# A two-layer graph network on one core: row statistics, odd-node counts and a weights' factor reordered in the prologue

## The diff under test

In the prologue, and nowhere else:

- **Statistics.** VectorE takes `bn_stats` of all 50 blocks, part by part; there is no `bn_aggr`. `join_stats` computes all means and variances at once from the halves' means and sums of squares. `row_sums`, `row_squares` and `square` on ScalarE go.
- **Odd nodes.** `search_odd` moves to ScalarE: for each chunk one activation Sign(2 * threshold + 1 - 2 * candidate) with an accumulator, the sum of signs being twice the count less 130. Three semaphores `odd0` to `odd2`; steps 0 to 2 ahead of chunk 0, steps 3, 4, 5 behind its units 5, 10, 15.
- **Factor.** The bound becomes one root of a weighted sum of squares (weights, embedding, bias), which three products on TensorE add up in PSUM; the broadcast and `weight_bounds` go, and with them two operations of `scale_weights`. The reciprocal and the weights' product now stand behind the first `search_runs`, the embedding's part (`scale_embedding`) behind the first `unpack`, both ahead of the first onehots. `split_bias` stands ahead of the first `search_runs`.
- **Candidates** lie in the first table's buffer instead of the second half of `ring`.
- **Order.** `load_x` 1 is issued right behind `load_x` 0. Onehots wait only for the first two turned copies (`mch_keys`), the last operation of batch 0 for the other three. `scale_rows` stands behind batch 1 of chunk 1 instead of batch 0. ScalarE takes its root behind unit 4 of chunk 1 (`ROOT_UNIT`), then five rows behind each of units 4 to 9. `rows_vector` 3 and 4 both stand behind batch 2; the low halves and TensorE's slices come one batch later, and three slices of the product lie behind the last window instead of two.

The diff, cut to its core:

```diff
@@ -54,17 +54,20 @@
+TBATCHES = BLOCKS // TBATCH
...
+ON_ACT_UNITS = ON_ACT * TBATCH // ROWS_UNIT
...
+ROOT_UNIT = 4
...
@@ -252,13 +252,12 @@
-        emb_sb, at = carve(early, at, TYPES, D)
-        sq, at = carve(early, at, D)
-        gtmp, at = carve(early, at, D)
+        sq, at = carve(early, at, 3, D)
...
+        cand, at = carve(early.bitcast(I32), at, CHUNKS, CAND)
...
@@ -367,8 +366,6 @@
-            sp.dma_start(emb_sb.rearrange("p t f -> p (t f)"), emb.rearrange("t f -> (t f)").partition_broadcast(128))\
-              .then_inc(sem("emb_rows_in"), 16)
...
@@ -446,7 +443,8 @@
-            gp.iota(thr1[:, :], [[WIN, CHUNKS]], base=1, channel_multiplier=BLOCKS, allow_small_or_imprecise_dtypes=True)
+            gp.iota(thr_odd[:, :], [[2 * WIN, CHUNKS]], base=1, channel_multiplier=2 * BLOCKS,
+                    allow_small_or_imprecise_dtypes=True)
...
@@ -587,16 +577,18 @@
         def vector_prepare(v, ch):
...
+            v.memset(least[:, :], 2e-35).then_inc(sem("least"), 1)
...
-            v.wait_ge(sem("weights_in"), 96)
-            v.tensor_tensor(sq[:, :], wm_sb[:, :], wm_sb[:, :], ALU.mult).then_inc(sem("squares"), 1)
+            weight_squares(v, ch)
+            split_bias(v, ch)
...
-            split_bias(v, ch)
-            row_stats(v, ch, 0)
+            scale_weights(v, ch)
+            row_stats(v, ch, 0, 0, XB)
...
+            row_stats(v, ch, 1, 0, XB)
...
-            weight_bounds(v, ch)
+            scale_embedding(v, ch)
...
         def split_bias(v, ch):
...
@@ -615,39 +607,44 @@
+        def weight_squares(v, ch):
...
+            v.wait_ge(sem("weights_in"), 96)
+            k = 3.0 / 32768 ** 2
+            v.scalar_tensor_tensor(sq[:, 0, :], wm_sb[:, :], k * 130.0, wm_sb[:, :], ALU.mult, ALU.mult)
+            v.scalar_tensor_tensor(sq[0:TYPES, 1, :], embs[:, :], k, embs[:, :], ALU.mult, ALU.mult)
+            v.scalar_tensor_tensor(sq[0:1, 2, :], bm_sb[0:1, :], k, bm_sb[0:1, :], ALU.mult, ALU.mult)\
+             .then_inc(sem("squares"), 1)
...
+        def row_stats(v, ch, k, a, b):
...
+            for n in range(k * XB + a, k * XB + b):
+                ch.did(v.bn_stats(xst[P, n, :], x_sb[P, n, :]))
...
+        def join_stats(v, ch):
...
+            ch.wait()
+            ch.did(v.tensor_tensor(xsum[P, :], xst[P, :, 1], xst[P, :, 4], ALU.add))
+            ch.did(v.tensor_tensor(xdif[P, :], xst[P, :, 1], xst[P, :, 4], ALU.subtract))
+            ch.did(v.tensor_tensor(xvar[P, :], xst[P, :, 2], xst[P, :, 5], ALU.add))
+            ch.wait(but=1)
+            ch.did(v.scalar_tensor_tensor(xdif[P, :], xdif[P, :], D / 4.0, xdif[P, :], ALU.mult, ALU.mult))
+            ch.did(v.tensor_scalar(nmean[P, :], xsum[P, :], -0.5, None, ALU.mult))
+            ch.wait(but=1)
+            ch.did(v.tensor_tensor(xvar[P, :], xvar[P, :], xdif[P, :], ALU.add))
+            ch.wait()
...
         def scale_weights(v, ch):
...
+        def scale_embedding(v, ch):
...
@@ -668,16 +665,18 @@
         def scale_rows(v, ch):
...
-            ch.did(v.tensor_tensor(run1[P, :], row[P, :], cnt1[P, :], ALU.add))
+            for k in range(JUNK):
+                v.wait_ge(sem(f"odd{k}"), len(range(k, CHUNKS, JUNK)))
...
+            ch.did(v.scalar_tensor_tensor(run1[P, :], odd_sum[P, :], 0.5, row[P, :], ALU.mult, ALU.add))
...
-            ch.did(v.tensor_tensor(nodes[:, 0, :], run1[P, :], run0[P, 0:CHUNKS], ALU.subtract))
-            ch.did(v.tensor_tensor(nodes[:, 1, :], run0[P, 1:CHUNKS + 1], run1[P, :], ALU.subtract))
-            ch.did(v.tensor_reduce(flags[P, 3:4], cnt1[P, :], AX, ALU.max))
+            ch.did(v.scalar_tensor_tensor(nodes[:, 0, :], run1[P, :], CAND / 2, run0[P, 0:CHUNKS], ALU.add, ALU.subtract))
+            ch.did(v.scalar_tensor_tensor(nodes[:, 1, :], run0[P, 1:CHUNKS + 1], -CAND / 2, run1[P, :], ALU.add,
+                                          ALU.subtract))
+            ch.did(v.tensor_reduce(flags[P, 3:4], odd_sum[P, :], AX, ALU.max))
...
-            v.wait_ge(sem("var0"), BLOCKS - len(ON_DVE) * XB)
-            v.wait_ge(sem("stats0"), 2 * len(ON_DVE))
...
@@ -705,7 +704,7 @@
         def onehots(v, ch, c, b):
...
-                v.wait_ge(sem("mch"), c + 1)
+                v.wait_ge(sem("mch_keys"), c + 1)
...
@@ -727,6 +726,8 @@
+            if b == 0:
+                v.wait_ge(sem("mch"), c + 1)
...
@@ -761,34 +762,34 @@
-                            scale_weights(v, ch)
+                            search_runs(v, ch, 2)
+                            row_stats(v, ch, 2, 0, XB)
...
-                            search_runs(v, ch, 2)
+                            unpack(v, ch, 1, 2)
+                            row_stats(v, ch, 3, 0, XB)
+                            search_runs(v, ch, 3)
...
-                            unpack(v, ch, 1, 2)
+                            row_stats(v, ch, 4, 0, XB)
...
-                            search_runs(v, ch, 3)
+                            join_stats(v, ch)
...
-                            for m in range(4):
-                                search_odd(v, ch, m)
...
-                        if b == 0:
-                            search_odd(v, ch, 4)
+                        if b == 1:
...
-                            search_odd(v, ch, 5)
-                            row_stats(v, ch, XP - 1)
...
-                        if b >= 1:
-                            low_rows(v, b - 1)
-                        if b in (1, 2):
-                            rows_vector(v, ch, b + 2)
+                        if b == 2:
+                            rows_vector(v, ch, 3)
+                            rows_vector(v, ch, 4)
+                        if b >= 2:
+                            low_rows(v, b - 2)
...
+                    low_rows(v, 3)
...
@@ -887,6 +888,15 @@
+        def search_odd(act, m):
...
+            a, b = STEPS[m]
+            act.wait_ge(sem(f"cand_in{m}"), 16 * (b - a))
+            for g in range(a, b):
+                positive(act, sem(f"odd{g % JUNK}"), g // JUNK)
+                act.activation(signs[P, g % JUNK, :], cand[P, g, :], ACT.Sign, bias=thr_odd[P, g:g + 1], scale=-2.0,
+                               accum_out=odd_sum[P, g:g + 1]).then_inc(sem(f"odd{g % JUNK}"), 1)
...
         def row_keys(act, g, n):
...
@@ -902,10 +912,11 @@
+            act.activation(mch[:, par, 0, :, :], spread(psTurn[:, 0, :], [128, CHWIN, 2]), ACT.Copy)
+            yield
+            act.activation(mch[:, par, 1, :, :], spread(psTurn[:, 1, :], [128, CHWIN, 2]), ACT.Copy,
+                           bias=-float(place * WIN * BLOCKS)).then_inc(sem("mch_keys"), 1)
+            yield
...
@@ -1004,52 +1010,39 @@
+        ODD_AT = {5: 3, 10: 4, 15: 5}
...
         def scalar_main(act):
...
+            load_x(act, 1)
...
+            act.wait_ge(sem("least"), 1)
+            act.activation(gsc[:, :], psB, ACT.Sqrt, bias=least[:, :]).then_inc(sem("wm_norm"), 1)
+            search_odd(act, 0)
+            search_odd(act, 1)
...
+            search_odd(act, 2)
...
+                    if c == 1 and u == ROOT_UNIT:
+                        act.wait_ge(sem("a_square"), 1)
+                        act.activation(a0[P, :], a0[P, :], ACT.Sqrt).then_inc(sem("a_root"), 1)
+                        act.wait_ge(sem("scale0"), 1)
+                    if c == 1 and ROOT_UNIT <= u < ROOT_UNIT + ON_ACT_UNITS:
+                        at = ROWS_UNIT * (u - ROOT_UNIT)
+                        for b in range(at, at + ROWS_UNIT):
...
+                    if c == 1 and u == ROOT_UNIT + ON_ACT_UNITS:
...
+                    if c == 1 and u == ROOT_UNIT + ON_ACT_UNITS + 1:
...
@@ -1058,18 +1051,10 @@
+                    if c == 0 and u == 1:
+                        row_keys(act, 1, 2)
+                    if c == 0 and u in ODD_AT:
+                        search_odd(act, ODD_AT[u])
...
@@ -1122,7 +1107,9 @@
-            pe.matmul(psB, ones[:, :], sq[:, :], start=True, stop=True).then_inc(sem("sq_sum"), 1)
+            pe.matmul(psB, ones[:, :], sq[:, 0, :], start=True, stop=False)
+            pe.matmul(psB, ones[0:TYPES, :], sq[0:TYPES, 1, :], start=False, stop=False)
+            pe.matmul(psB, ones[0:1, :], sq[0:1, 2, :], start=False, stop=True).then_inc(sem("sq_sum"), 1)
...
         def turn_tensor(pe, g):
@@ -1207,8 +1194,8 @@
-                    if c == 1 and w % BATCH == BATCH - 1 and w >= 2 * BATCH - 1:
-                        t = w // BATCH - 1
+                    if c == 1 and w % BATCH == BATCH - 1 and w >= 3 * BATCH - 1:
+                        t = w // BATCH - 2
...
@@ -1227,8 +1214,9 @@
-                    pe.wait_ge(sem("tab0"), BLOCKS // TBATCH)
-                    product0(pe, 0, 2 * BLOCKS - 2 * TBATCH, 2 * BLOCKS)
+                    for t in (TBATCHES - 2, TBATCHES - 1):
+                        pe.wait_ge(sem("tab0"), t + 1)
+                        product0(pe, 0, 2 * TBATCH * t, 2 * TBATCH * (t + 1))
...
```

101 lines of the change are left out of this document (10 added, 91 removed).

## The computation

```
edge_index = stack([src, dst])
h = maximum(layernorm(x), 0)
# L0: deg[n] = edges that leave n; norm = clip(deg, 1)^-0.5
#     relu(segment_sum((h * norm)[src], dst)) @ W.T + b
x = x + L0(h, src, dst, W, b)
h = maximum(layernorm(x), 0)
# L1: segment_sum(h[src] @ W_msg.T + b_msg + edge_embed[type], dst), then a GRU cell
x = x + L1(h, edge_index, edge_type, ...)
```

## Baseline

| | |
|---|---|
| median of 3 runs | 956.79 us |
| the profiled execution | 956.22 us |
| its span, first to last instruction | 953.0 us |
| TensorE busy | 844.3 us (89%) |
| VectorE busy | 787.6 us (83%) |
| ScalarE busy | 516.1 us (54%) |
| GpSimd busy | 80.8 us (8%) |
| mean granted TensorE clock | 0.996 |

### One profiled run, no edit

How to read it: one execution, slowest core, us unless ns; L and a number is a source line. 1 busy time by engine, 2 the same in 40 slices (tenths; PEclk the granted TensorE clock), 3 DMA queues, 4 the chain that set the end, 5 groups by cost and what they waited for, 6 DMA issues and landing times.

```text
span 953.0 us, 21174 instructions
## 1 busy us (share of the span) xinstructions
PE 844.3 (89%) x8958; PEld 753.1 (79%) x8958; DVE 787.6 (83%) x1146; ACT 516.1 (54%) x997; POOL 80.8 (8%) x76
## 2 busy tenths in 40 slices
PE   2241889999999999999999999889999999999995
PEld 1131778888888888888888888778988889888984
DVE  4999899999999999999999993286676667766885
ACT  1968668888878888888888885111111111111111
POOL 6870102001020020000000000000000000000000
PEclk9999999999999999999999999999999999999998
DMA  4741325434355343454333420557766776667650
GB/s 110 151 145 63 130 99 213 166 141 171 142 228 205 150 166 147 166 205 188 151 141 147 189 95 12 141 195 277 271 233 241 277 286 232 239 262 292 247 210 17
DMA packets 38741, 170.01 MB, mean 178 GB/s; under 512 B 8157, under 2 KB 21668, under 8 KB 35697
## 3 DMA queue, kind: packets, MB, share of 16 engines
q1 hardware_dynamic: 32332, 160.84, 44.9%
q0 software_dynamic: 6000, 6.48, 2.8%
q10 hardware_dynamic: 308, 1.28, 0.4%
HBM read 88.52 MB, written 80.00 MB: 177 GB/s over the span
## 4 chain that ended last, share of the span: by engine, by line
PE 57%; DVE 25%; ACT 10%; issue 3%; DMA 3%; POOL 1%; DVEq 0%; SPq 0%; POOLq 0%; ACTq 0%
PE ps L1283 27%; PE ps L1158 14%; DVE work L717 9%; DVE work L724 7%; PE ps L1147 7%; ACT ring L931 6%; DVE work L730 2%; PE ps L1249 2%; PE ps L1250 2%; DMA tab<-dst 1%; PE ps L1170 1%; ACT tab L947 1%; PE ps L1184 1%; PE ps L1254 1%; PE ps L1253 1%
## 5 line engine op out<-in xcount | busy, mean ns | idle before, releaser
L1147 PE MATMUL ps<-work 128*128 128x106 f16 x3125 | 428.7, 215 | 67.2 <-ACT ring L931 56.6
L1158 PE MATMUL ps<-ring,tab 125*128 125x250 f16 x2500 | 414.8, 272 | 0.6 <-ACT ring L936 0.6
L931 ACT ACTIVATE ring<-ps 128x848 f16<-128x848 f32 x375 | 329.4, 881 | 75.1 <-PE ps L1147 69.6
L1147 PEld LDWEIGHTS ps<-work 128*128 128x128 f16 x3125 | 287.3, 100 | 88.2 <-ACT ring L931 57.2
L1283 PE MATMUL ps<-ring,tab 125*128 125x250 f16 (+1 forms) x2500 | 276.8, 269 | 0.0
L1283 PEld LDWEIGHTS ps<-ring,tab 125*128 125x128 f16 (+1 forms) x2500 | 242.5, 97 | 28.5
L1158 PEld LDWEIGHTS ps<-ring,tab 125*128 125x128 f16 x2500 | 244.0, 98 | 24.8 <-ACT ring L936 0.9
L717 DVE TENSOR_TENSOR work<-iota_row,mch 128x3150 f16<-128x3150 f16 x125 | 225.0, 1800 | 8.6 <-PE ps L1147 8.0
L724 DVE TENSOR_TENSOR work<-iota_w,mch 128x1250 f16<-128x1250 f16 x250 | 193.9, 817 | 0.0
L803 DVE TENSOR_TENSOR work<-work,ring 125x3250 f16<-125x3250 f16 (+1 forms) x92 | 161.8, 1780 | 0.5 <-DMA ring<-adjacency 0.4
L1100 ACT ACTIVATE raw<-ps,bg 128x250 f32<-128x250 f32 x50 | 20.7, 466 | 175.0 <-PE ps L1250 175.0
(11 more groups left out here) (165 smaller groups left out, 596.6 us busy)
## 6 DMA issues: line engine op xcount, KB each, us to landing
adjacency<-ring SPq DMA_DIRECT2D x23, 2937.5 KB
ring<-adjacency SPq DMA_DIRECT2D x46, 812.5 KB, 6.4
ring<-adjacency SPq DMA_DIRECT2D x46, 750.0 KB, 9.1
adjacency<-ring SPq DMA_DIRECT2D x23, 183.1 KB
h_turned<-hst SPq DMA_DIRECT2D x25, 125.0 KB
raw<-h_turned SPq DMA_DIRECT2D x25, 125.0 KB, 2.1
out<-x_sb SPq DMA_DIRECT2D x25, 125.0 KB
x_sb<-x SPq DMA_DIRECT2D x3, 560.0 KB
```

The source lines that it names most:

```text
L931: act.activation(to(x * 2 * u, 2, x), ps[:, s:s + 2, 0:x * SLOTS].rearrange("p b (x h) -> p h b x", h=SLOTS), ACT.Copy).then_inc(sem("evac ...
L1147: last = pe.matmul(ps[:, 2 * (u % 2) + i // BANKW, o:o + WCOLS], lohot[:, s, k, :], combo[:, s, k, :], start=True, stop=True)
L1158: mm = pe.matmul(psD[c % 2], tabv[0][P, h, s, :], adj[c % 2][P, h, :], start=i == 0, stop=i == 2 * BLOCKS - 1)
```

## On the chip

Faster: a run takes 1.0% less time than it did.

The changed kernel takes **946.89 us** (median of 4 runs, 946.03 to 947.99) against 956.82 before (4 runs, 954.11 to 956.87): a ratio of 0.990, 95% interval 0.9884 to 0.9915. The forecast was 945.4 in 941.0 to 951.5. The profiled execution took 946.63 us with a span of 944.9; before, 956.22 and 953.0.

The account below looks back on a forecast made before the run. VectorE's queue before chunk 2 was taken to bound the part changed: 24.2 us off less 14.0 on gives 10.2, plus 1.2 in chunk 2 is 11.4, from 956.22 to 944.8, as median 945.4; range 941.0 to 951.5.

Parts of the forecast that it names:

- First onehots: VectorE's start of chunk 0's onehots in the prologue: 24.3 us, with a wait of 0.25 for the turned keys.
- Third step's candidates: Prologue: wanted at 27.8 us instead of 38.4, so VectorE newly waits 1.7 us for them, bounds 0 and 7.
- rival of starved transfers: Ahead of chunk 2, slow small packets on q0 make VectorE wait 6 us more than reckoned: 951 us; chance 0.20.
- Signs: ScalarE's count of odd nodes ahead of chunk 2: 25 signs at 0.39 us each, 9.7 us, priced like Square.
- rival of the table load: Sign needs a table load on ScalarE: 946.7 us, or 948 with two on the path; chance 0.05.
- The root: ScalarE's root in chunk 1, wanted at 67.3 us, ready at 70.1: answer takes 2.8, so 2.4 more; bounds 0.5 and 4.
- High halves: VectorE's wait for ScalarE's high halves of the table ahead of chunk 2: 1.9 us where it waited 4.4.
- Sum to chunk 2: VectorE's queue before chunk 2: 24.2 us off, 14.0 on, net 10.2, so chunk 2's onehots at 98.7.
- TensorE behind it: TensorE's start of chunk 2, after three product slices ending chunk 1: 105.4 us, 9.3 earlier.
- that rival: TensorE's start of chunk 2 decides, so only 9.3 or 6.5 us comes: 947.5 to 950.3 us; chance 0.08.
- catch-up of 1.2: In chunk 2 the wait for VectorE's norm shrinks from 3.29 to about 2.4 us: 1.2 gained, between 0 and 2.
- Slower, by the clock: Rival: prologue idling keeps TensorE's clock low through chunk 2, costing 16 us, 961 us; chance 0.03.

Follow-up runs that it names:

- odd_on_vector: Changed kernel with the odd nodes counted on VectorE again at their old places, and no signs on ScalarE: 955.07 us, ratio 0.9985 to the kernel before.
- x_behind_step2: Changed kernel with x's parts 3 and 4 and the three late weights issued only once the third step's candidates have landed: 945.99 us.
- no_stats_3_4: Changed kernel without VectorE's bn_stats of x's parts 3 and 4, their place set to constants: 944.58 us.
- control: The changed kernel run once more with nothing altered, as a measure for the three kernels beside it: 947.28 us.

## Looking back

### Why the prediction was right, point by point

The forecast of 945.4 missed the 946.89 by 1.5 us, and its mechanism held: the time came off VectorE's queue before chunk 2. But one of the signs by which I was to be wrong did appear, a single wait ahead of chunk 2 of over 4 us (4.18), and the total is near because other terms were missed the other way.

- **The stage that pays.** Right: from 140 us to the last `aggr` but one nothing moved but by 0.3 us, and what came in the span was earned on VectorE's queue before chunk 2. `odd_on_vector` gives back 7.4 us there, and 8.2 in time.
- **First onehots.** 24.73 for 24.3, with 0.24 of waiting for 0.25. The 0.4 is a wait of 0.37 for the first edges, which had no term. That it is so near is in part luck: in the six kernels that are the same up to there the start is 23.8 to 25.7.
- **Third step's candidates.** The term that was most mis-sized: 4.18 us for 1.7, inside its bounds of 0 to 7. I took q0's mean pace over 14 us; in the changed kernel its pace is two paces, 0.06 MB in 4 us while x passes and 0.48 MB in 4 us after. In the six kernels the wait is 3.4 to 5.1. The rival of starved transfers had this wait right (4), and the rest wrong: there followed none for the edges and none for the fourth step (0 for my 0.5, 2.7 and 2.0 for the rival's), as the waits cover each other. `x_behind_step2` shows the exchange: without the first wait the two others appear. The rival's own sum was wrong: 2.3 + 2.7 + 1.5 is 6.5 and not 6, which is 951.9, outside the range that was said to hold it.
- **Statistics and joining.** Parts at 2.02 for 2.03; joining 0.94 for 1.1.
- **Signs.** One every 0.39 us, as taken from the squares, and no load of a table before layer 1. By the Trainium skill (ScalarE: Activation LUTs, section on table sets) its absence from the filler functions spoke for a switch; the trace shows none here, and the rival of the table load falls.
- **The root.** The answer took 1.65 us for 2.8, so 1.3 more than before instead of 2.4. The wait came at 71.39 and not between 67 and 70. That the 2.5 us lost at the third step let ScalarE come nearer is not shown: without that loss the wait is 1.77 to 2.10, with it 1.49 to 2.13.
- **High halves.** 1.9 for 1.9.
- **Sum to chunk 2.** 0.4 + 2.5 - 0.5 - 1.1 = 1.3 us, which is 100.04 against 98.7.
- **TensorE behind it.** `aggr` at 107.33, 7.5 us earlier, for the forecast 9.3: it missed with VectorE and, as I read it, as the slice at 93.97 took 4.37 us for 20. That it did not decide is right, though that rival's 947.5 lies nearer to the result than my 945.4: this `aggr` comes 5.9 to 7.3 us behind the onehots in the 14 traces, and the norm 20.6 behind them in all. The norm's wait did shrink, 1.94 for 3.29. The catch-up of 1.2 was 0 between the two profiled executions, 30.15 from onehots to the next `aggr` in both, since the clock fell in both. In the five traces in which it did not, 1.4 came back (28.7). So the term had its price right, and whether it is paid is left to the execution; it was no effect of the change, as I took it.
- **Slower, by the clock.** It did not come. The idling did lower the granted clock to 0.70 before 100 us, but it was full within the three last slices (60 in 6.61, the pitch of 2.20 for 20), where VectorE sets the pace. The rival's price was misread: 3.67 for 20 against 2.31 is 0.63 of the pace and not half, 0.07 us a matmul and not 0.1, and the granted clock of that slice was 1.00.
- **Nothing moves in layer 1.** Wrong by 1.1 us in this pair of traces: the wait for the turned rows was 0.85 longer. The control, the same kernel, gave 370.6 us from the last `aggr` but one to the end where the changed kernel gave 368.8, so the 1.1 lies within what one kernel scatters. In the frame of one execution: 1.3 + 0.9 + 1.1 lost against the forecast, 1.5 gained outside the span, which makes 946.63 instead of 944.8. That the error is small owes something to luck, as these last two have opposite signs.
- **Sums that do not come out.** The bounds named add up to 4.9 us at their best and 13.5 at their worst, 940.5 and 958.9, not 937 and 960. Three slices at 3.67 end at 109.5, which leaves 5.2 us of TensorE's start and not 6.5.

What stays open: why q0 is that slow beside q1, what makes the clock fall in chunk 2 in one execution and not in another, and the time outside the span. This is no fixed number: 1.9 to 4.2 us over 37 executions of the kernel before, and 2.0 to 4.5 over 12 of `odd_on_vector`, both with a median of 3.1, but 1.7 to 2.2 in every execution of the changed kernel and of all its other variants. It goes with the place of the odd nodes' count, and is worth about 1 of the 9.9 us; by what way, no run tells.

### What to carry to other kernels

Work taken from a full engine in a stage with many small fetches does not arrive whole, as the next fetch is then wanted earlier: of the 4.18 us of waiting that `x_behind_step2` removed 0.95 arrived, and of the 4.05 us of work in `no_stats_3_4` 2.3. `odd_on_vector`, whose 9.2 us lie behind nearly all the fetches, shows 7.4. A check that nobody's result waits for should stand neither ahead of the loop in an in-order queue nor should its load stand ahead of small transfers that are wanted: moving both was worth 6.8 us here, moving the load alone lost 4.4. So test such an edit together with its partner before it is dropped.
